# Gated linear attention and a low-rank feed-forward: order and queues of the first loads

**Profile.** The page is one execution under the profiler, slowest core; times in us unless marked ns, Lnnn a source line. Parts: engine busy times, 40 slices in busy tenths (PEclk is TensorE's granted clock), DMA queues, the critical chain, the costliest instruction groups (busy, mean ns, idle before and its releaser), DMA issues.

```text
span 81.6 us, 1348 instructions; the slowest of 8 cores (78.8 to 81.6 us)
## 1 busy us (share of the span) xinstructions
PE 71.6 (88%) x480; PEld 59.4 (73%) x480; DVE 46.5 (57%) x121; ACT 39.5 (48%) x95; POOL 34.5 (42%) x54
## 2 busy tenths in 40 slices
PE   4997349999999998469999999999999899899950
PEld 4996136878888885349898998778997788568630
DVE  0024799035990399895019997077996985340270
ACT  1422544628279828983080000998619428519000
POOL 5507618910019920999690000489118716300000
PEclk9999985559999999999999999999999999999999
DMA  0899999994000000000000000000000000000033
GB/s 5 161 259 328 266 290 304 366 240 130 0 0 0 8 4 0 0 4 0 0 4 8 0 0 0 0 0 0 8 0 0 0 0 0 0 0 8 0 124 134
DMA packets 3159, 5.40 MB, mean 66 GB/s; under 512 B 368, under 2 KB 1936, under 8 KB 3152
## 3 DMA queue, kind: packets, MB, share of 16 engines
q1 hardware_dynamic: 2816, 4.85, 19.8%
q10 hardware_dynamic: 336, 0.46, 2.6%
HBM read 4.75 MB, written 0.52 MB: 65 GB/s over the span
## 4 chain that ended last, share of the span: by engine, by line
PE 57%; DVE 16%; ACT 8%; DMA 8%; issue 3%; POOL 3%; SPq 1%; POOLq 1%; DVEq 0%
PE bank L737 9%; DMA x_pre<-x_pre_dram 8%; PE bank L830 5%; PE bank L915 5%; PE bank L788 4%; PE bank L694 4%; PE bank L716 3%; PE bank L696 3%; PE bank L695 3%; PE bank L840 3%; DVE xn_own L637 3%; PE bank L704 2%; PE bank L806 2%; PE bank L923 2%; PE bank L885 2%
## 5 line engine op out<-in xcount | busy, mean ns | idle before, releaser
L368 ACT ACTIVATE sq<-bank 128x128 f32<-128x128 f32 x16 | 4.2, 292 | 8.4 <-PE bank L840 8.3
L928 PE MATMUL bank<-zeros 128*128 128x128 f32 x42 | 6.9, 338 | 1.1 <-POOL zeros L245 1.1
L928 PEld LDWEIGHTS bank<-zeros 128*128 128x128 f32 x42 | 6.6, 251 | 1.1 <-POOL zeros L245 1.1
L619 DVE SCALAR_TENSOR_TENSOR gate<-bank,rrms,gate 128x128 f32<-128x128 f32 x16 | 4.5, 343 | 3.3 <-POOL rrms L313 2.7
L264 POOL TENSOR_TENSOR wv_lo<-wv,wv_hi 128x1024 fp32r<-128x1024 f32 x1 | 2.6, 2617 | 7.4 <-ACT wv_hi L394 7.4
L475 DVE BATCH_NORM_STATS2 stats_pre<-x_pre 128x6 f32<-128x256 f32 x4 | 1.6, 423 | 6.8 <-DMA x_pre<-x_pre_dram 6.8
L597 DVE COPY_PREDICATED probs<-causal,bank 128x512 f32<-128x512 uint32 x4 | 2.7, 726 | 4.6 <-PE bank L806 4.6
L264 POOL TENSOR_TENSOR wg_lo<-wg,wg_hi 128x1024 fp32r<-128x1024 f32 x1 | 3.4, 3428 | 3.6 <-DVE wg_hi L470 3.6
L311 POOL TENSOR_TENSOR meansq<-ssq,eps_sum 128x4 f32<-128x4 f32 x4 | 0.8, 202 | 9.4 <-ACT sq L368 9.4
L694 PE MATMUL bank<-wv_hi,xT_own_hi 128*128 128x512 f32 x8 | 3.3, 415 | 1.4 <-ACT vals L355 1.4
L359 ACT ACTIVATE gate<-bank 128x512 f32<-128x512 f32 x4 | 2.5, 623 | 3.5 <-PE bank L696 3.5
(11 more groups left out here) (176 smaller groups left out, 212.0 us busy)
## 6 DMA issues: line engine op xcount, KB each, us to landing
x_pre<-x_pre_dram SPq DMA_DIRECT2D x4, 128.0 KB, 5.5
x_own<-x_own_dram SPq DMA_DIRECT2D x2, 256.0 KB, 6.7
wv<-wv_dram SPq DMA_DIRECT2D x1, 512.0 KB, 8.3
wg<-wg_dram SPq DMA_DIRECT2D x1, 512.0 KB, 9.7
wo<-wo_dram SPq DMA_DIRECT2D x1, 512.0 KB, 9.6
v<-v_dram SPq DMA_DIRECT2D x1, 512.0 KB, 10.6
out<-x_pre SPq DMA_DIRECT2D x4, 128.0 KB, 2.0
wq<-wq_dram ACTq DMA_DIRECT2D x1, 256.0 KB, 6.0
```

Source lines behind the costliest of these rows:

```text
L368: s = act.activation(sq[:, hh, e], banks[SCORE_BANK[pair][hh]][:, e], ACT.Square, accum_out=ssq[:, j, 2 * m + hh:2 * m + hh + 1])
L619: yj = dve.scalar_tensor_tensor(out=y[:, j, e], in0=banks[SCORE_BANK[pair][hh]][:, i * dv:(i + 1) * dv], scalar=rrms[:, j, 2 * m + hh:2 * ...
L928: mm(banks[WARM_BANK][:, 0:P], zeros[:, :], zeros[:, :], start=True, stop=True)
```

**Timings so far.**

| What | Value |
|---|---|
| Time, median of 3 runs | 83.38 us (83.37 to 83.84) |
| Profiled execution, its time | 83.32 us |
| Span of its slowest core (core 1) | 81.6 us; all cores 78.8 to 81.6 us |
| Busy share on core 1 | PE 88%, DVE 57%, ACT 48%, POOL 42% |
| Granted TensorE clock, core 1 | 1.00 to 9 us, 0.95 from 9 to 12, 0.50 from 12 to 18, 0.91 from 18 to 21, then 1.00 |
| Granted TensorE clock, core 5 | 1.00 throughout |
| DMA share, core 1 | 0.56 up to 5 us, 0.93 to 1.02 from 5 to 18 us |

**Task.**

```python
def _gla_forward(x, Wq, Wk, Wv, Wg, gk_w1, gk_w2, gk_b2, g_norm_w, Wo):   # B=4, L=1024, D=256, H=4, C=64
    q, k, v = x @ Wq, x @ Wk, x @ Wv
    gk = jax.nn.log_sigmoid(x @ gk_w1 @ gk_w2 + gk_b2) / GATE_NORM
    ...
    Bcum = jnp.cumsum(gc, axis=3)
    def step(Hst, inp):
        qi, ki, vi, bi = inp
        qg = qi * jnp.exp(bi) * scale
        kg = ki * jnp.exp(-bi)
        o_inter = jnp.einsum('bhcd,bhde->bhce', qg, Hst)
        A = jnp.einsum('bhtd,bhsd->bhts', qg, kg) * causal
        o_intra = jnp.einsum('bhts,bhse->bhte', A, vi)
        b_last = bi[:, :, -1:, :]
        kH = ki * jnp.exp(b_last - bi)
        H_new = jnp.exp(b_last).transpose(0, 1, 3, 2) * Hst + jnp.einsum('bhcd,bhce->bhde', kH, vi)
        return (H_new, o_inter + o_intra)
    ...
    o = o / rms * g_norm_w * silu(x @ Wg)
    return o @ Wo

x = x + _gla_forward(_layernorm(x), ...)
x = x + (gelu(_layernorm(x) @ U1 @ V1 + b1) @ U2 @ V2 + b2)
```

**Patch.** Prefix tiles 0 and 2 stay on SyncE's queue and tiles 1 and 3 go to ScalarE's queue, ahead of the small weights. wq moves to SyncE's queue behind the core's own tokens, and ScalarE makes its high part after it has taken the low-rank gate product of the prefix. GpSimd computes both scales of the prefix norm before the low part of w2.

```diff
--- before.py
+++ after.py
@@ -213,18 +213,20 @@
 
         @block.sync
         def _(sp):
-            def load_tokens(g, src):
+            def load_tokens(g, src, hs):
                 n = NT // len(x_in[g])
-                for h, arrived in enumerate(x_in[g]):
+                for h in hs:
+                    arrived = x_in[g][h]
                     js = slice(h * n, (h + 1) * n)
                     sp.dma_start(x[g][:, js, :], src[:, js, :]).then_inc(arrived, 16)
 
             def load(name, dst, src):
                 sp.dma_start(dst, src).then_inc(in_of[name], 16)
 
-            load_tokens(PRE, x_pre)
+            load_tokens(PRE, x_pre, (0, 2))
             load("wk", raw["wk"][:, :, :], wk_d)
-            load_tokens(OWN, x_own)
+            load_tokens(OWN, x_own, range(2))
+            load("wq", raw["wq"][:, :, :], wq_d)
             load("wv", raw["wv"][:, :, :], wv_d)
             load("wg", raw["wg"][:, :, :], wg_d)
             load("wo", raw["wo"][:, :, :], wo_d)
@@ -275,11 +277,12 @@
             pool.wait_ge(consts, 2)
             pool.wait_ge(after_zero, 2)
             pool.wait_ge(probs_zero, 1)
+            norm_scale(PRE, (0, 1))
+            norm_scale(PRE, (2, 3))
+            pool.wait_ge(rstd_done[PRE], 2)
             pool.wait_ge(w2_hi, 1)
             pool.tensor_tensor(w2_split[LOW:2 * LOW, :], w2[LOW:2 * LOW, :], w2_split[LOW:2 * LOW, :].bitcast(F32), ALU.subtract).then_inc(w2_lo, 1)
             pool.wait_ge(w2_lo, 1)
-            norm_scale(PRE, (0, 1))
-            norm_scale(PRE, (2, 3))
             norm_scale(OWN, (0, 1))
             norm_scale(OWN, (2, 3))
             pool.wait_ge(shift_done, 2)
@@ -324,8 +327,9 @@
 
         @block.scalar
         def _(act):
-            for name, dst, src in (("small", pack[:, :], small), ("wq", raw["wq"][:, :, :], wq_d)):
-                act.dma_start(dst, src).then_inc(in_of[name], 16)
+            for h in (1, 3):
+                act.dma_start(x[PRE][:, h, :], x_pre[:, h, :]).then_inc(x_in[PRE][h], 16)
+            act.dma_start(pack[:, :], small).then_inc(in_of["small"], 16)
             act.preload_act_table_set("softplus")
 
             def take_xT(g):
@@ -399,12 +403,12 @@
             act.activation(neg_bias[:, :], gate_bias, ACT.Copy, scale=-1.0).then_inc(neg_done, 1)
             act.wait_ge(w2_lo, 1)
             act.dma_start(w2_split[3 * LOW:4 * LOW, :].bitcast(F32), w2_split[LOW:2 * LOW, :].bitcast(F32)).then_inc(w2_again, 16)
-            weight_hi("wq")
             weight_hi("wk")
             take_xT(PRE)
             norm((0, 1))
             norm((2, 3))
             take_low(PRE)
+            weight_hi("wq")
             take_xT(OWN)
             act.wait_ge(neg_done, 1)
             soft_gates(PRE)
```

**Predicted.** The slowest core was taken as bound by transfers, then TensorE. Its second gate product moves from 18.90 to about 17.3, a 1.6 us gain; less 0.2 for scatter, 83.4 - 1.4 = 82.0 us, range 80.5 to 83.9.

**Outcome.** Run time went up by 2.1%.

| | Before | Changed |
|---|---|---|
| Median of 20 executions each | 83.56 us (81.92 to 84.44) | 84.31 us (83.54 to 89.1) |
| Profiled execution: spans of the cores | 78.8 to 81.6 us | 80.7 to 82.1 us |
| Mean granted clock of the cores | 0.958 to 1.000, three cores at 1.000 | 0.958 to 0.979, none at 1.000 |

The ratio is 1.021 (95% interval 1.013 to 1.029). It keeps only executions within 1.5% of each kernel's fastest, which for the kernel before are the two of 20 at 81.92 and 82.78 us; the medians alone give 84.31 / 83.56 = 1.009. Either way the change is slower; whether by 1% or by 2% hangs on these two executions. The forecast was 82.0 us.

The account below looks back on a forecast made before the run.

Parts of the forecast that it names:

- the prefix gains about 1.5 us by using two queues and leaving wq behind: Prefix loads on the SyncE and ScalarE queues: by bytes, the last prefix tile some 1.5 us earlier, near 6.4 us.
- the small weights land where wq did, near 7.3 us: ScalarE's queue: small weights land near 7.3 us (1.25 issue plus 6.0) instead of 5.6.
- the issue of w2's copy moves to 9.1 us: Copy of the split w2 (L401): issued near 9.1 instead of 7.27 us, arriving near 16.5 after 7.4 us.
- the 1.3 us of the forecast: TensorE before the gate's second product (L725): arrives near 15.2 us at full clock, waits about 1.3 us for w2's copy.
- the first projection gains 0.8 us: Start of the first projection: about 0.8 us earlier, not 1.5, as ScalarE's wk copy ends near 11.4 instead of 12.2.
- TensorE's pause shortens and the slowest core gets its clock back: TensorE behind the warm-up: shorter pause, full clock on the slowest core, which ran at 0.958 and took 81.6 us.
- the whole forecast gain: Slowest core, gate's second product from 18.90 to about 17.3: 1.6 us, less 0.2 for scatter between cores, so 1.4 us.
- The way to slower that I named: w2's copy lands at 18 us or later, a wait over 2 us drops the clock: 84.3 us; slower by over 1%: 0.17.

**Why the prediction was wrong.**

**The main cause.** In the change the small weights stand behind two prefix tiles on ScalarE's queue and land at 8.7 to 9.7 us instead of 4.0 to 6.0. ScalarE can take the transposed prefix only after its copies of them, GpSimd's low part of w2, the issue of w2's copy and wk's high part, so the first projection starts at 12.7 to 13.8 us on every core. TensorE has little to do between the end of its warm-up and that projection, and its clock falls to 1.2 GHz, the lower of its two levels. Before the change that happened on some of the cores, 5 of 8 in the profile (on another chip 49 of 104 core spans had a mean clock below 0.99); after it, on all 8, and on 155 of the 160 core spans in 20 executions. With warm-up products put into the pauses of the changed kernel and nothing else changed, 77 of 80 core spans had a clock of 0.99 or more, and the kernel took 82.31 us beside 82.66 us for the kernel before on the same chip; a variant of the change without that filling (it differs in the order of two steps on VectorE) took 83.93 us there. The Trainium skill says of this clock, in "TensorE: Matmul & The Clock Gate", section "What's actually happening", that "the default state is throttled, and activity releases the throttle"; the trace agrees: on the slowest core TensorE worked 0.86 of the 3 us from 9 to 12 and had a clock of 0.50 from 12 to 18 us, and the full clock came back behind 3 us of unbroken work.

**That the prefix gains about 1.5 us by using two queues and leaving wq behind: about right.** Its last statistics start at a mean of 6.1 us instead of 8.1, and on the slowest core the last two tiles reach them at 6.61 us, 1.3 us earlier than before and near the 6.4 of the forecast.

**That the small weights land where wq did, near 7.3 us: wrong, and the step that failed.** I took the landing of wq, which was behind 161.5 KB on that queue, as that of the small weights behind 256 KB of prefix tiles, as if only the bytes on the queue counted. The queue carries 417.5 KB in either case, but its last transfer took 8.0 us to land instead of the 6.0 of wq (the slowest core of either profile), and it was issued at 1.73 us, as the third, not at 1.25. So the small weights landed 1.4 to 2.4 us later than forecast. This is not peculiar to them: with the small weights put first, prefix tile 3 in the last place took up to 8.6 us and the kernel was 3.6% slower than before (there the new order on GpSimd also holds w2's low part behind that tile). With wq put ahead of the small weights, again 417.5 KB, these took 4.0 to 6.8 us, so the bytes alone do not tell the landing. Why the last place is that slow here was not isolated. The queue's packets rise from 336 to 480 for the same 0.46 MB, as the prefix moves in packets of 1 KB and wq in packets of 2 KB. The Trainium skill ("DMA: Bandwidth & Descriptors", section "Queues, rings and completion order") says that each DMA engine takes turns between the queues, a packet at a time, where a packet holds several descriptors, the single pieces of a transfer (which the profile's packets of 1 and 2 KB seem to be). The later landing would agree with that if a turn of this queue moves fewer bytes when its pieces are small, but no run here varied the size of the pieces alone.

**That the issue of w2's copy moves to 9.1 us: 1.3 to 2.3 us too early.** It was at 10.4 to 11.4 us, all from the step before. The mechanism behind it was seen: where the clock was kept, TensorE waited 1.35 us for that copy on the slowest core, against the 1.3 us of the forecast. That the sizes meet is partly luck, as both TensorE and the copy came about 1.4 us later than forecast, and on six of the eight cores the wait was under 0.3 us. In the change itself the clock hides it, as TensorE arrives late anyway.

**That the first projection gains 0.8 us: wrong in sign.** Its mean went from 12.2 to 13.1 us, and on the slowest core of each profile from 12.30 to 13.77.

**That TensorE's pause shortens and the slowest core gets its clock back: wrong, and it held the whole forecast gain.** I watched only the wait ahead of the first transpose, which did shrink, from 1.72 to 0.56 us, and left out that pauses would open behind the second tile (2.15 us) and ahead of the projection (1.08 us). The way to slower that I named was that w2's copy lands at 18 us or later and the clock falls in the wait for it. That is not what happened: the clock fell near 11.4 us on the slowest core, right behind the pause of 2.15 us, and by 13.8 us on every other. That the 84.3 us which I gave to that way meets the measured 84.31 us is luck.

**The size of the loss.** Most of it is the price of the clock. On the cores that had no second stretch of lower clock, filling the pauses took the slowest span from 82.0 to 80.3 us in the changed order (the unfilled kernel being the variant of 83.93 us), and from 80.7 to 80.1 us in the kernel before, each pair on one chip. The pauses thus cost 1.7 us in the one and 0.6 us in the other, and the difference of 1.1 us covers the 0.75 us between the medians, 84.31 and 83.56. The loss is no larger because the core that sets the time has the low clock in both kernels: on it the second gate product moved from 18.90 to 19.46 us, and the end from 81.6 to 82.1. Where the low stretch lies seems to count as well: of the cores with a mean clock of 0.976 to 0.979, the two of the kernel before whose clock fell near 11.2 us ended at 79.8 and 80.1 us, while one whose clock fell near 14.4 us ended at 81.4, and the four of the changed kernel, where it fell from 12.8 to 13.8 us, at 80.7 to 81.5. Whether the later start costs anything at the full clock is open: with the pauses filled, the mean spans are 79.7 us in the changed order and 79.6 us in the order before, but on two chips, and the ratios to the kernel before are 1.003 and 0.993.

**What stays open.** With the small weights on SyncE's queue instead, the first projection came at a mean of 11.3 us, but the kernel took 83.66 us beside 83.55 us for the one before. A core that got them at 8.10 us still lost its clock and ended at 81.2 us, one that had them at 6.33 us ended at 77.2. On that chip four cores had a second stretch of lower clock from about 24 to 40 us in either kernel, and in most executions one of them was the slowest. On the other four the slowest span was 79.9 us instead of 80.7, on few executions, so how much of a gain that chip hid is open. What that order brings with the pauses filled was not tried, nor was the new order on GpSimd by itself.

**What to carry to other kernels.**

Before a small transfer is moved behind others, follow who waits for it in order on every engine, not only who reads it: here 161.5 KB of gate weights held the projection of the keys. Take the landing time of a transfer from a row in the same place of the same queue, with like transfers ahead of it, and not from the sum of bytes ahead of it: 256 KB ahead gave 4.0 to 6.8 us in one order and 6.9 to 8.0 us in another. Where TensorE has just been warmed up, add up all its pauses until steady work, and look at the clock of every core: the slowest one sets the time, and an earlier load helps only when that core keeps its clock.

**What the runs showed of the hardware.**

- Behind prefix tiles, the last transfer of ScalarE's queue landed 8.0 to 8.6 us after its issue on the slowest cores, and the small weights, where they stood first on it, 3.2 to 5.2 us after theirs. Over the span SyncE's queue moved 4.85 MB in 2672 packets beside it, and ScalarE's 0.46 MB in 480, so the packets of the latter are about half as large.
- Filling TensorE's pauses with eight more products on zeros raised the mean clock from 0.958 to 0.979 in the changed kernel to 0.996 to 1.000, and shortened the mean span from 81.5 to 79.3 us, though the chips differ. On one chip, the changed kernel with another order on VectorE had a mean of 81.3 us over its executions, and the filled kernel 79.7 us.
- One chip gave cores 4 to 7 a second low stretch, 0.84 of the clock from 24 to 40 us while TensorE was busy for 14.68 of 16 us (core 7), and another gave cores 0 to 3, or two of them, one of 0.81 for some 5 us near 30 us in three of four profiles. So a pause is not the only thing that lowers it.
